# Dense experts in coarse and fine parts: three fp32r products for one fp32 product, the token front dealt out over the experts

## What was changed

All three products of the experts (w1, w2, next_w) are taken with operands cut in two fp32r parts: a coarse one, copied by ScalarE, and a fine one, the difference, formed by VectorE. Three fp32r products (coarse by coarse, fine by coarse, coarse by fine) take the place of one fp32 product. Weights are split in halves while the expert before runs. Only four tiles pass through the front ahead of the first expert; experts 0 to 5 carry two tiles each between their products. The unit of work is now a pair of h units (12 products), and y follows two pairs behind, piece by piece. Additions, gelu and sums of o are taken for both tiles at once. GpSimd sends 34 DMAs in stage f, the rest in stage d. The 16 weight transposes move from the head of stage d to the tail of stage f.

```diff
-    GT = sb(c, "f_GT", [128, 2, 2048])
-    NW = sb(c, "f_NW", [128, 2, 256])
+    GH = [sb(c, f"f_GH{i}", [128, 2, 2, 128], F32R) for i in range(3)]
+    GL = [sb(c, f"f_GL{i}", [128, 2, 2, 128], F32R) for i in range(3)]
...
+    W1L = [K.over(f"f_W1L{i}", f"f_W1{i}", 0, [128, 2, 1024]) for i in range(2)]
+    W2L = [K.over(f"f_W2L{i}", f"f_W2{i}", 0, [128, 8, 256]) for i in range(2)]
+    W1H = [K.over(f"f_W1H{i}", "a_QH", 8192 * i, [128, 2, 1024]) for i in range(2)]
+    W2H = [K.over(f"f_W2H{i}", "a_QH", 16384 + 8192 * i, [128, 8, 256]) for i in range(2)]
+    NW = sb(c, "f_NW", [128, 2, 256])
+    NWL = K.over("f_NWL", "f_NW", 0, [128, 2, 256])
+    NWH = sb(c, "f_NWH", [128, 2, 256], F32R)
+    HT = [sb(c, f"f_HT{i}", [128, 2, 256]) for i in range(4)]
+    HTL = [K.over(f"f_HTL{i}", f"f_HT{i}", 0, [128, 2, 256]) for i in range(4)]
+    HTH = [sb(c, f"f_HTH{i}", [128, 2, 256], F32R) for i in range(4)]
+    YTH = [sb(c, f"f_YTH{i}", [128, 2, 256], F32R) for i in range(2)]
+    YTL = [sb(c, f"f_YTL{i}", [128, 2, 256], F32R) for i in range(2)]
...
-        for i in range(20):
-            if i < 16:
-                yield "turn", i
-            if 2 <= i < 18:
-                yield "a", i - 2
-            if i >= 4:
-                yield "turn_g", i - 4
-        for e in range(8):
-            n = 0
-            for f in range(8):
-                yield "h", e, f
-                if e == 7:
-                    yield "xt", f
-            for d in range(2):
-                yield "y", e, d
-                if e == 7:
-                    yield "xt", 8 + 2 * d
-                    yield "xt", 9 + 2 * d
-            if e == 6:
+        for kind, i in (("turn", 0), ("turn", 1), ("turn", 2), ("a", 0), ("turn", 3), ("a", 1), ("turn_g", 0), ("a", 2),
+                        ("turn_g", 1), ("a", 3), ("turn_g", 2), ("turn_g", 3)):
+            yield kind, i
+            if kind == "turn_g" and i in (1, 3):
+                yield "split1", 0, i // 2
+        for P in range(34):
+            e, p = divmod(P, 4)
+            if P == 1:
+                yield "split_n",
+            if P < 32:
+                yield "h", P
+                if e < 6:
+                    i = 2 * e + 4
+                    for kind, n in ((("turn", i),), (("a", i), ("turn", i + 1)), (("turn_g", i), ("a", i + 1)),
+                                    (("turn_g", i + 1),))[p]:
+                        yield kind, n
+                if p < 2:
+                    yield "split2", e, p
+                elif e < 7:
+                    yield "split1", e + 1, p - 2
+            if P == 32:
+                yield "marks", 0
+            if P >= 2:
+                yield "y", P - 2
+            if P == 33:
+                yield "marks", 1
+            if p == 2 and e:
+                yield "o", e - 1
+            if P == 26:
                 yield "root", 0
-            for m in range(2):
-                yield "o", e, m
+            if 29 <= P < 33:
+                for n in range(3):
+                    yield "xt", 3 * (P - 29) + n
+        yield "o", 7
         yield "root", 1
+        for j in range(2):
+            for w in range(2):
+                yield "wt", w, j
         for n in range(12, 16):
             yield "xt", n
+        for j in range(2):
+            yield "wt_copy", 0, j
 
...
             elif kind == "h":
-                e, f = a
-                bk = f % 3
-                n = 8 * e + f
-                pe.wait_ge(w1_in[e % 2], e // 2 + 1)
-                pe.wait_ge(gt_act, 16)
+                P, = a
+                e, p = divmod(P, 4)
+                pe.wait_ge(w1l_dve, 2 * e + p // 2 + 1)
+                pe.wait_ge(gl_dve, 2 * e + 2)
                 pe.wait_ge(cc_dve, 1)
-                if f > 2:
-                    pe.wait_ge(h_act, n - 2)
-                elif e:
-                    pe.wait_ge(h_act, 8 * (e - 1) + (6 + f if f < 2 else 5) + 1)
-                for k in range(2):
-                    ins = mm(pe, bank(bk)[:, 0:256].rearrange("p (m t) -> p m t", m=2), W1[e % 2][:, k, 128 * f:128 * f + 128],
-                             gt_pair[k][:, :, 128 * e:128 * e + 128], k == 0, k == 1)
-                ins.then_inc(*h_pe.up())
+                for f in (2 * p, 2 * p + 1):
+                    n = 8 * e + f
+                    if n > 2:
+                        pe.wait_ge(h_act, n - 2)
+                    parts = [(W, G, k) for k in range(2) for W, G in ((W1H, GH), (W1L, GH), (W1H, GL))]
+                    for q, (W, G, k) in enumerate(parts):
+                        ins = mm(pe, bank(n % 3)[:, 0:256], W[e % 2][:, k, 128 * f:128 * f + 128],
+                                 G[e % 3][:, k, :, :].rearrange("p m t -> p (m t)"), q == 0, q == 5)
+                    ins.then_inc(*h_pe.up())
             elif kind == "y":
-                e, d = a
-                pe.wait_ge(w2_in[e % 2], e // 2 + 1)
-                if e:
-                    pe.wait_ge(y_dve, 2 * e - 1 + d)
-                for f in range(8):
-                    pe.wait_ge(h_act, 8 * e + f + 1)
-                    ins = mm(pe, bank(3 + d)[:, 0:256], W2[e % 2][:, f, 128 * d:128 * d + 128], HT[e % 2][:, f, :], f == 0, f == 7)
+                P, = a
+                e, p = divmod(P, 4)
+                pe.wait_ge(w2l_dve, 2 * e + p // 2 + 1)
+                pe.wait_ge(hl_dve, P + 1)
+                for d in range(2):
+                    if e:
+                        pe.wait_ge(yl_dve, 2 * e - 1 + d)
+                    parts = [(W, h, j) for j in range(2) for W, h in ((W2H, HTH), (W2L, HTH), (W2H, HTL))]
+                    for q, (W, h, j) in enumerate(parts):
+                        ins = mm(pe, bank(3 + d)[:, 0:256], W[e % 2][:, 2 * p + j, 128 * d:128 * d + 128],
+                                 h[P % 4][:, j, :], p == 0 and q == 0, p == 3 and q == 5)
                 ins.then_inc(*y_pe.up())
             elif kind == "o":
-                e, m = a
-                pe.wait_ge(y_dve, 2 * (e + 1))
-                pe.wait_ge(nw_in, 1)
+                e, = a
+                pe.wait_ge(yl_dve, 2 * (e + 1))
+                pe.wait_ge(nwl_dve, 1)
                 if e:
-                    pe.wait_ge(o_dve, 2 * e - 1 + m)
-                for k in range(2):
-                    ins = mm(pe, bank(5 + m)[:, 0:256], YT[e % 2][:, k, 128 * m:128 * m + 128], NW[:, k, :], k == 0, k == 1)
+                    pe.wait_ge(o_dve, e)
+                for m in range(2):
+                    parts = [(y, N, k) for k in range(2) for y, N in ((YTH, NWH), (YTH, NWL), (YTL, NWH))]
+                    for q, (y, N, k) in enumerate(parts):
+                        ins = mm(pe, bank(7)[:, 256 * m:256 * m + 256], y[e % 2][:, k, 128 * m:128 * m + 128], N[:, k, :],
+                                 q == 0, q == 5)
                 ins.then_inc(*o_pe.up())
...
+            elif kind == "turn_g":
+                t, = a
+                v.wait_ge(gt_act, t + 1)
+                tt(v, gated(GL, t), halves(bank(back_bank(t))[:, 0:256]), gated(GH, t).bitcast(F32),
+                   ALU.subtract).then_inc(*gl_dve.up())
+            elif kind == "split1":
+                e, i = a
+                half = slice(512 * i, 512 * i + 512)
+                v.wait_ge(w1h_act, 2 * e + i + 1)
+                tt(v, W1L[e % 2][:, :, half], W1[e % 2][:, :, half], W1H[e % 2][:, :, half].bitcast(F32),
+                   ALU.subtract).then_inc(*w1l_dve.up())
...
+            elif kind == "h":
+                P, = a
+                v.wait_ge(hh_act, P + 1)
+                tt(v, HTL[P % 4][:, :, :], HT[P % 4][:, :, :], HTH[P % 4][:, :, :].bitcast(F32),
+                   ALU.subtract).then_inc(*hl_dve.up())
...
+                        v.wait_ge(yh_act, 2 * e + d + 1)
+                        sst(v, YTL[e % 2][:, d, :], by, bias, YTH[e % 2][:, d, :].bitcast(F32), ALU.add,
+                            ALU.subtract).then_inc(*yl_dve.up())
...
+            elif kind == "split1":
+                e, i = a
+                half = slice(512 * i, 512 * i + 512)
+                s.wait_ge(w1_in[e % 2], e // 2 + 1)
+                s.e.copy(W1H[e % 2][:, :, half], W1[e % 2][:, :, half]).then_inc(*w1h_act.up())
...
             elif kind == "h":
-                e, f = a
-                n = 8 * e + f
-                s.wait_ge(h_pe, n + 1)
-                if e > 1:
-                    s.wait_ge(y_pe, 2 * (e - 1))
-                s.e.activation(HT[e % 2][:, f, :], bank(f % 3)[:, 0:256], ACT.Gelu,
-                               bias=CC[:, 8 * e + f:8 * e + f + 1]).then_inc(*h_act.up())
+                P, = a
+                e, p = divmod(P, 4)
+                for j in range(2):
+                    n = 2 * P + j
+                    s.wait_ge(h_pe, n + 1)
+                    if P > 3:
+                        s.wait_ge(y_pe, P - 3)
+                    s.e.activation(HT[P % 4][:, j, :], bank(n % 3)[:, 0:256], ACT.Gelu,
```

(156 more changed lines are left out.)

93 lines of the change are left out of this document (55 added, 38 removed).

## The program it belongs to

```python
x = _layernorm(x + attn(x, ...)); x = _layernorm(x + xattn(x, ...))
# the dense experts, E = 8; each token belongs to the expert of its place
x_attn = _layernorm(x_flat, ln_g, ln_b) @ attn_w + attn_b + x_flat
g = x_attn.reshape(MICRO_BATCHES, E, tpe, Dx)          # 128 tokens x 2 per expert, Dx = 256
h = gelu(einsum('metd,edf->metf', g, w1) + b1)         # 256 -> 1024
y = einsum('metf,efd->metd', h, w2) + b2               # 1024 -> 256
out = gelu(y @ next_w + next_b)
x = _layernorm(x + out)
x = _layernorm(x + nystrom_graph_layer(x, ...)); ...   # two more layers
```

## The kernel as it stood

| | before |
|---|---|
| time, median of 3 runs | 2411.66 us (2408.19 to 2421.38) |
| the profiled execution's own time | 2408.95 us |
| its span in the trace | 2407.2 us |
| TensorE busy (share of the span) | 2273.7 us (94%) |
| VectorE busy | 1517.8 us (63%) |
| ScalarE busy | 1107.6 us (46%) |
| GpSimd busy | 1067.4 us (44%) |
| granted TensorE clock, mean of the span | 0.972 |

### Its profile

How to read it: one execution, slowest core, us unless ns; L and a number is a source line. 1 busy time by engine, 2 the same in 40 slices (tenths; PEclk the granted TensorE clock), 3 DMA queues, 4 the chain that set the end, 5 groups by cost and what they waited for, 6 DMA issues and landing times.

```text
span 2407.2 us, 34175 instructions
## 1 busy us (share of the span) xinstructions
PE 2273.7 (94%) x12950; PEld 1436.9 (60%) x12950; DVE 1517.8 (63%) x2295; ACT 1107.6 (46%) x2368; POOL 1067.4 (44%) x780
## 2 busy tenths in 40 slices
PE   8999999889999999999999999899899799989998
PEld 4333443367765555546555555787567567768887
DVE  6888688367756667673666667622454666565556
ACT  2677677733324444441444444423321577643223
POOL 2556547424446888873687885433201222000000
PEclk7999999999999999999999999999999899989999
DMA  6544333232110111121010110363201520020001
GB/s 134 148 86 99 76 60 68 72 85 38 1 18 6 12 14 15 15 46 22 6 15 11 15 15 15 80 175 92 88 1 54 128 64 7 1 74 6 1 1 36
DMA packets 137805, 114.21 MB, mean 47 GB/s; under 512 B 74565, under 2 KB 114995, under 8 KB 137257
## 3 DMA queue, kind: packets, MB, share of 16 engines
q1 hardware_dynamic: 100585, 111.61, 16.9%
q0 software_dynamic: 36864, 0.15, 4.3%
q10 hardware_dynamic: 192, 0.26, 0.0%
HBM read 85.99 MB, written 13.39 MB: 41 GB/s over the span
## 4 chain that ended last, share of the span: by engine, by line
PE 75%; DMA 8%; DVE 8%; ACT 4%; issue 3%; POOL 2%; SPq 1%; ACTq 0%; POOLq 0%; DVEq 0%
PE PS L128 72%; DMA adj<-e_EE,e_IX 7%; PE PS L1291 1%; ACT a_P L884 1%; DVE g_SS L132 1%; DVE c_MX L1995 1%; POOL e_EQ L137 1%; DVE c_AC L132 1%; PE PS L360 1%; SPq L154 1%; DVE g_st L1382 0%; ACT g_SS L1484 0%; POOL X L132 0%; PE PS L361 0%; DVE a_MX L759 0%
## 5 line engine op out<-in xcount | busy, mean ns | idle before, releaser
L353 POOL DMA_INDIRECT adj<-e_EE,e_IX x256 | 421.4, 1646 | 400.4 <-DMA adj<-e_EE,e_IX 343.0
L1995 DVE TENSOR_REDUCE c_MX<-PS 128x2 f32<-128x1024 f32 x256 | 312.9, 1222 | 170.4 <-PE PS L128 170.4
L132 POOL TENSOR_TENSOR c_AC<-c_AC,c_P 128x1024 f32<-128x1024 f32 x145 | 365.9, 2523 | 48.4 <-DVE c_AC L132 41.5
L2094 ACT ACTIVATE c_P<-PS 128x1024 f32<-128x1024 f32 x256 | 251.9, 1025 | 210.0 <-PE PS L128 208.6
L759 DVE TENSOR_REDUCE a_MX<-PS 128x2 f32<-128x1024 f32 x256 | 304.1, 1220 | 53.4 <-PE PS L128 51.8
L884 ACT ACTIVATE a_P<-PS 128x512 f32<-128x512 f32 x512 | 270.0, 603 | 83.0 <-PE PS L128 82.1
L128 PE MATMUL PS<-c_P,c_VV 128*64 128x512 f32 x1024 | 247.7, 605 | 0.0
L137 POOL TENSOR_SCALAR e_EQ<-e_KR,e_KC 128x128 bf16<-128x128 f32 x256 | 164.6, 643 | 142.5 <-DMA e_KR<-adj_key 93.3
L128 PE MATMUL PS<-a_QS,a_KS 64*128 64x512 f32 x512 | 190.9, 455 | 12.0 <-ACT a_P L884 6.9
L128 PEld LDWEIGHTS PS<-a_QS,a_KS 64*128 64x128 f32 x512 | 82.6, 186 | 162.1 <-ACT a_P L884 99.3
L128 PE MATMUL PS<-a_KS,a_QS 48*128 48x512 f32 (+1 forms) x512 | 167.8, 470 | 9.6 <-DVE a_MX L759 9.6
(11 more groups left out here) (509 smaller groups left out, 4606.3 us busy)
## 6 DMA issues: line engine op xcount, KB each, us to landing
e_KR<-adj_key SPq DMA_DIRECT2D x64, 256.0 KB, 3.4
f_W<-in_L_ffn_w SPq DMA_DIRECT2D x16, 1024.0 KB, 7.2
c_RB<-c_r SPq DMA_DIRECT2D x58, 128.0 KB, 2.9
g_FB<-in_fside_1x16xSxS SPq DMA_DIRECT2D x8, 616.0 KB, 8.0
adj<-e_zt SPq DMA_DIRECT2D x16, 256.0 KB, 4.2
adj<-e_EE,e_IX POOLq DMA_INDIRECT x256, 3.2
d_AJ<-adj SPq DMA_DIRECT2D x8, 512.0 KB, 9.0
a_KS<-a_KH SPq DMA_DIRECT2D x30, 128.0 KB, 3.5
```

The lines of the kernel that those rows point to most:

```text
L132: return v.e.tensor_tensor(o, a, b, op)
L353: g.e.indirect_dma_start(self.adj, bass.IndirectOffsetOnAxis(ap=self.IXE[:, k:k + 1], axis=0), self.EE[:, k:k + 1], None, compute_op=ALU.a ...
L1995: v.e.reduce_max(MX[:, w % 2, :, qt, kh], bank(0, 2).rearrange("p (h n) -> p h n", h=2), AX, negate=True).then_inc(*smax_dve.up())
L2094: s.e.activation(PB[t % NP][:, :, :].rearrange("p h n -> p (h n)"), bank(2 + 2 * (t % 2), 2), ACT.Exp, scale=0.125).then_inc(*st_act.up())
```

## Measured

Change in run time: -0.89%.

The changed kernel takes 2394.34 us, median of five runs (2392.18 to 2394.71), beside 2411.66 us for the kernel before (2403.73 to 2421.38 in five runs); the ratio is 0.9911, 95% interval [0.9882, 0.9941]. That is 17.3 us less, faster by 0.9%, and inside the predicted range. The span of the profiled execution fell from 2407.2 to 2390.4 us.

A forecast was written before the change was run, and what follows sets the result against it. TensorE was taken to bound stage f, where the change acts. From 2411.7 us, 21 us for cheaper products and 5 us for tail and fill came off, 6 us of stalls were added: about 2391 us, range 2378 to 2406.

The forecast's parts named there:

- The price of a product: Stage f experts: fp32 product 0.45 us, fp32r product of 256 columns 0.125 us; 2.7 us less per expert, 21 us for eight.
- The stalls against it: Stage f: first expert waits for its weight split, pairs wait now and then for casts; about 6 us lost.
- The front's TensorE work only changes place: Front of stage f: its TensorE work stays and only moves; its idle time was small, so no gain was counted.
- The transposes in the tail: Tail of stage f: sixteen transposes fit into 6 us of TensorE idle time in 10 us, some 3 us gained.
- The sends and the fill: Stage f's late edge sends hold the landmark rows' fill until about 1712 us; 34 sends end this, some 2 us gained.
- tail and fill: End of stage f: transposes in the tail, some 3 us, and the earlier fill, some 2 us; 5 us in the sum.
- The chains stall the pairs: Stage f experts: cast chains cost 3 us more for each of eight, gain gone, about 2416 us; no separate chance given.

## Review

### Why the prediction was right, and where its terms were not

The time came out as forecast: 2391 us predicted, 2394.34 us measured, 0.9911 of the time before. The main cause is that three fp32r products cost TensorE less than one fp32 product, 0.36 us against 0.4325 us, and that TensorE sets the pace of the middle experts: with the products made whole again and all else of the change kept, a middle expert took 18.15 us instead of 15.5 us, and the stage up to the next stage's landmark products took 166.9 us instead of 158.6 us. But that is only 8.3 of some 16.4 us that this stretch gained (175.0 us before). The other 8.1 us come from the new order and the moved work, which the prediction had as nought or elsewhere, so that the total came out within 3 us of the forecast is in part luck.

**The price of a product: right.** 0.125 us was taken for an fp32r product of 256 columns and 0.45 us for an fp32 product; the starts in the traces lie 0.120 us and 0.4325 us apart. The forecast 21 us of TensorE work is 20.9 us. (The 0.45 us came from dividing the whole 34 us of two experts by 75; over the 32.84 us in which TensorE was busy it would have been 0.435. Eight times the 2.7 us is 21.6, and the sum 2391.7 us; this changes nothing.) The Trainium skill's FP8 and Floating Point Precision, TensorE Precision Notes, counts a true FP32 product as four passes; the measured ratio of 3.6 to one fp32r product is near it. By the page's count three products would save a quarter of TensorE's time, by estimate; the traces show a sixth (0.0725 of 0.4325 us).

**The stalls against it: under-sized.** 6 us were put against the 21 us, for the wait for the first weight split and for casts now and then; 12.6 us went (20.9 less 8.3). The kernel with whole products and all else kept shows where; the marks are the additions on VectorE behind each expert's product with next_w, and between two marks the two kernels do the same products, in three parts or whole.

- Up to expert 0's mark, 5.8 us: 52 products should have gained 3.8 us, and the stretch was 2.1 us longer. TensorE waited 5.2 us instead of 2.0 us, since the chain of waits there runs over the first weight splits on ScalarE and VectorE and the gelus behind them; and the granted clock was 0.76 from 1538 to 1545 us, where with whole products it was 1.00.
- From expert 0 to expert 5, 2.8 us: the saving came out almost whole (10.2 of 13.1 us for 180 products). TensorE waited 2.4 us, and not at all with whole products.
- From expert 5 to expert 7, 3.9 us: TensorE had 4.1 us less to do (56 products), and the two kernels were 0.2 us apart. Here ScalarE works without a pause from 1650.2 to 1658.6 us on gelus, casts and weight splits. TensorE waited 7.3 us in all instead of 4.9 us, which is 2.4 us, and behind waits of 1.8 and 2.0 us it went through some microseconds at down to half the clock, while with whole products the clock stayed full. The clock's part is 1.5 us: the kernel with the transposes put back, the same up to there and with the same 7.3 us of waits, kept 1.00 and needed 31.3 instead of 32.8 us.

Removing the two function table loads of 1.28 us in the last stretch shortened both kernels by 1.3 us and left the gap at 0.1 us, so the loads aren't the reason. The waits and the clock are read from the traces; no run took the casts alone out. The prediction named the waits and put them too small; that the clock can fall behind them it didn't have.

**"The front's TensorE work only changes place": wrong as a term.** With all 16 tiles taken through the front ahead of the first expert, and all else kept, the stage took 163.4 us instead of 158.6 us: dealing out is worth 4.8 us. The prediction looked for idle time in the old front and found little; it missed the wait at each expert's end, where y must be ready, and after the change cut in two parts, before the next product. TensorE stood there for 4.0 us in all before the change, for 8.3 us with the split and the front first, and for 2.5 us with the tiles dealt out.

**The transposes in the tail: right place, gain given back.** They were forecast at 3 us. They take 3.5 us alone before the change and lie in idle time after it, and the landmark products begin 2.3 us earlier than with the transposes put back. But with the transposes put back the granted clock rose while they ran, and the landmark products behind them ran at full clock, 3.5 us from the first start to the last; without the transposes ahead of them they ran at 0.66 and took 5.4 us. Only 0.4 us is left at the first product that reads the landmark rows.

**The sends and the fill: near nought.** 2 us were expected from the fill that GpSimd made only at 1712 us. From the last landmark product's end to the first product that needs the filled rows and the transposed weights it takes 3.9 us before and 3.6 us after; TensorE had other products to do. Standing in the chain of waits was not the same as being late. The sends didn't hold the next stage's start either: before the change TensorE entered it at 1701.7 us, while they went on to 1711.0 us. The smaller number was needed all the same: with 34 sends GpSimd comes free at 1685.4 us, and the next stage's fill starts at 1686.2 us. Ten more at about 3.3 us each would hold that fill for some 33 us, by estimate; this wasn't tried.

**Two errors of opposite sign.** 21 less 6 us was 15 us for the products and brought 8.3 us; the front was 0 and brought 4.8 us; tail and fill were 5 us and brought about 0.7 us (0.4 and 0.3). The parts run alone don't add up to the whole exactly (some 1 us of the gain up to the landmark products belongs to none of them; the pairing of the additions and gelus was not tried alone).

**"The chains stall the pairs": close.** This was the rival: 3 us more for each expert, and the gain is gone. With the third product left out, 34.6 us less for TensorE, the stage got only 8.4 us shorter in the trace, and the kernel took 2389.56 us (a ratio of 0.9910 to its runs of the kernel before, no better than the 0.9911 of the whole change). From expert 0 to expert 4, 2.4 us of 17.3 us came out. So the forecast load of about 14 us for ScalarE and VectorE per expert, close under TensorE's 16 us, was the right picture (they are busy for 11.7 to 12.8 us of a middle expert's 15.5 us): in the middle their chain, with the clock at 0.97 under these waits, left only about 0.6 us an expert (2.4 us over four) of what cheaper products save.

### What to carry to other kernels

Price a split product by the distance of starts, and then price the casts by the queue they stand in: here TensorE's saving came out almost whole in the middle, where ScalarE and VectorE had a little room, and not at all at the start and the end, where TensorE waited for them and its clock fell. Small independent work of another phase has a place in the waits that the split itself makes, at the ends of accumulations; here it was worth 4.8 us. A piece of work moved off the head of a stage may have been what ran while the clock came up, so compare at a mark some products later.

### What the runs showed of the hardware that was not expected

- The granted clock of TensorE can fall behind short waits in a stage that is otherwise full: after waits of 1.8 and 2.0 us it went from 1.00 to 0.50 (1660 to 1662 us) and matmuls came 0.21 us apart instead of 0.12. The same code in another run, with the same two waits, kept 1.00 and was 1.5 us faster in that stretch.
- A square root between gelus costs ScalarE two table loads of 1.28 us, as the Trainium skill's ScalarE: Activation LUTs, What ACT_TABLE_LOAD costs, has it (about 1283 ns). That section adds a drain and gives 2.66 us for a switch; taking out both switches here shortened the path by 1.3 us in all, less than the two loads themselves: TensorE's wait for the gelus behind them was 1.8 us with the loads and 0.4 us without. No drain shows in this trace: the load before the gelu begins 0.02 us after the square root ends, and the gelu 0.01 us after the load (1650.23 us).
- Executions differ ahead of the change: stage f began between 1524.1 and 1544.1 us in the eight traces, behind stages whose code is the same in all. Inside stage f the repeat is far better: from the first norm to expert 5's addition the three kernels that agree up to there took 117.8, 118.2 and 118.0 us. For a change in one stage the marks of the trace told apart what the times of whole runs could not.
